# One-hot comparisons of a graph kernel issued for 16 nodes per VectorE operation instead of 8

**Profiler page.** How to read it: one execution, slowest core, us unless ns; L and a number is a source line. 1 busy time by engine, 2 the same in 40 slices (tenths; PEclk the granted TensorE clock), 3 DMA queues, 4 the chain that set the end, 5 groups by cost and what they waited for, 6 DMA issues and landing times. The chain is left out here.

```text
span 2025.2 us, 43537 instructions
## 1 busy us (share of the span) xinstructions
PE 1815.4 (90%) x16004; PEld 1608.0 (79%) x16004; DVE 1507.8 (74%) x3137; ACT 1396.4 (69%) x2320; POOL 146.1 (7%) x129
## 2 busy tenths in 40 slices
PE   0665899999999999999994599999999999999998
PEld 0543789889888988988983499988888888888887
DVE  5958889889889988988978767655555555555554
ACT  5646978778777877877872377766666666666664
POOL 4773000000000000000003100000000000000000
PEclk9775999999999999999996699999999999999999
DMA  6552000000000000000032200000000000000000
GB/s 209 160 179 65 2 13 7 8 12 7 13 7 13 7 7 13 7 13 7 10 105 78 76 9 1 9 9 11 11 1 12 11 1 11 11 12 1 11 11 11
DMA packets 46468, 58.82 MB, mean 29 GB/s; under 512 B 4215, under 2 KB 42159, under 8 KB 46284
## 3 DMA queue, kind: packets, MB, share of 16 engines
q1 hardware_dynamic: 40684, 39.59, 6.3%
q0 software_dynamic: 5600, 16.44, 2.6%
HBM read 43.10 MB, written 12.92 MB: 28 GB/s over the span
## 5 line engine op out<-in xcount | busy, mean ns | idle before, releaser
L907 PE MATMUL psum<-vring,counts_t 128*128 128x258 f16 x4802 | 664.3, 278 | 64.0 <-issue 34.4
L907 PEld LDWEIGHTS psum<-vring,counts_t 128*128 128x128 bf16 x4802 | 442.6, 99 | 129.8 <-issue 43.3
L1494 DVE TENSOR_TENSOR h_lo<-relu_out,h_hi 128x512 fp32r<-128x512 f32 (+1 forms) x416 | 274.1, 660 | 353.4 <-ACT h_hi L761 351.8
L759 ACT ACTIVATE relu_out<-psum,bn_cols 128x512 f32<-128x512 f32 (+1 forms) x416 | 315.0, 757 | 291.2 <-PE psum L991 283.5
L672 ACT ACTIVATE counts<-psum 128x392 bf16<-128x392 f32 x800 | 384.2, 497 | 176.4 <-PE psum L882 165.6
L1339 DVE TENSOR_TENSOR acc<-acc,psum 128x516 f32<-128x516 f32 (+1 forms) x700 | 431.7, 618 | 84.8 <-PE psum L907 81.2
L688 ACT ACTIVATE counts_t<-psum,p_round 128x896 bf16<-128x896 bf16 x350 | 352.5, 1007 | 14.9 <-PE psum L891 13.7
L761 ACT ACTIVATE h_hi<-psum,bn_cols 128x512 fp32r<-128x512 f32 (+1 forms) x416 | 312.4, 751 | 0.0
L882 PE MATMUL psum<-hot_hi,hot_lo 128*128 128x98 bf16 x3200 | 262.0, 210 | 16.0 <-ACT counts L672 11.2
L1326 DVE TENSOR_TENSOR hot_lo<-wide_lo,iota_lo 128x1024 bf16<-128x1024 bf16 x400 | 271.6, 683 | 2.9 <-PE psum L882 2.9
L882 PEld LDWEIGHTS psum<-hot_hi,hot_lo 128*128 128x128 bf16 x3200 | 216.2, 99 | 44.9 <-ACT counts L672 12.0
(11 more groups left out here) (163 smaller groups left out, 1941.8 us busy)
## 6 DMA issues: line engine op xcount, KB each, us to landing
values_scratch<-vs SPq DMA_DIRECT2D x7, 906.5 KB, 5.1
x_sb<-in_x_dram SPq DMA_DIRECT2D x7, 896.0 KB, 9.5
x_again<-in_x_dram SPq DMA_DIRECT2D x7, 896.0 KB, 5.2
vring<-values_scratch SPq DMA_DIRECT2D x24, 258.0 KB, 2.9
out_dram<-acc SPq DMA_DIRECT2D x10, 512.0 KB, 2.9
w_stage<-in_L_ffn_W_dram SPq DMA_DIRECT2D x4, 1024.0 KB, 11.2
w_stage<-in_L_ffn_Wo_dram SPq DMA_DIRECT2D x2, 1024.0 KB, 7.7
out_dram<-acc SPq DMA_DIRECT2D x3, 384.0 KB, 2.9
```

What stands on the lines that cost most here:

```text
L759: act.activation(relu_out[layer][m][:, 0:n * P], psum[:, 2 * layer + m, 0:n * P], ACT.Relu, bias=shift, scale=scale)
L907: last = pe.matmul(psum[:, 4 + 2 * (slot % 2) + r, 0:VW], counts_t[par][tile][:, hi * P:(hi + 1) * P], vring[par][:, tile, half * VW:(half ...
L1494: dve.tensor_tensor(h[1][:, m, 0:n * P], relu_out[l][m][:, 0:n * P], h[0][:, m, 0:n * P].bitcast(f32), ALU.subtract).then_inc(h_ready[l], 1)
```

**Starting point.**

| | us |
|---|---|
| median of 3 runs | 2028.68 (2028.09 to 2031.71) |
| the profiled execution's own time | 2026.84 |
| its span | 2025.2 |
| whole span: TensorE, VectorE, ScalarE busy | 1815.4, 1507.8, 1396.4 |
| 250 to 950 us: TensorE, VectorE, ScalarE busy | 664.67, 642.41, 548.91 |
| 250 to 950 us: TensorE idle at issue, before L907 | 34.4 |
| 250 to 950 us: VectorE idle, waiting for TensorE, before L1339 | 55.7 |

**Task.**

```python
def _L0_gnn_ref(x, edge_index, W1, b1, W2, b2):
    row, col = (edge_index[0], edge_index[1])
    neigh = x[col]
    h = jax.nn.relu(neigh @ W1 + b1)
    w = jax.nn.sigmoid(h @ W2 + b2)
    num = jax.ops.segment_sum(neigh * w, row, num_segments=N_NODES)
    den = jax.ops.segment_sum(w, row, num_segments=N_NODES)
    return jnp.where(den > 0, num / jnp.maximum(den, 1e-12), 0.0)

x = x + _L0_gnn_ref(_layernorm(x), stack([src, dst]), ...)
x = x + _L0_ffn_ref(_layernorm(x)[None], ...)[0]   # 8 experts, 3 layers each, softmax routing
```

**Modification.** A group of 16 list columns had four comparisons: the columns 0 to 7 and 8 to 15 of `hot_lo`, and the same of `hot_hi`. It now has two, each over all 16 columns. The operations per round fall from 32 to 16. They are still spread over the 28 slots by the same formula, so they now fall behind the slots 1, 3, 5 and 6 of every seven. Buffers, waits and signals are per group as they were.

```diff
-HOT_OPS = 4
+HOT_OPS = 2
...
             def hot(b, par, op):
-                g, kind, half = op // HOT_OPS, op % HOT_OPS // 2, op % 2
+                g, kind = op // HOT_OPS, op % HOT_OPS
...
-                n, c0 = CG // 2, half * (CG // 2)
-                last = dve.tensor_tensor(out_[g % RING][:, c0:c0 + n, :].rearrange("p c (m r) -> p c m r", r=SUB),
-                                         src[par][:, g * CG + c0:g * CG + c0 + n, :].unsqueeze(2).broadcast_to([P, n, w // SUB, SUB]),
-                                         iota[:, 0:w].rearrange("p (m r) -> p m r", r=SUB).unsqueeze(1).broadcast_to([P, n, w // SUB, SUB]),
+                last = dve.tensor_tensor(out_[g % RING][:, :, :].rearrange("p c (m r) -> p c m r", r=SUB),
+                                         src[par][:, g * CG:(g + 1) * CG, :].unsqueeze(2).broadcast_to([P, CG, w // SUB, SUB]),
+                                         iota[:, 0:w].rearrange("p (m r) -> p m r", r=SUB).unsqueeze(1).broadcast_to([P, CG, w // SUB, SUB]),
                                          ALU.is_equal)
```

**Estimate beforehand.** TensorE was taken to set the pace, with VectorE close behind. Late drains over 23 rounds, a little absorbed at round boundaries, gave +21 us, less 1 us before the rounds, +20 us: 2048 us, range 2034 to 2056.

**After the run.** Run time went up by 1.3%.

| | before | after |
|---|---|---|
| median, us | 2028.38 (4 runs, 2026.72 to 2031.71) | 2053.65 (4 runs, 2052.08 to 2057.81) |
| span of the profiled execution, us | 2025.2 | 2050.4 |
| granted TensorE clock, mean | 0.948 | 0.949 |

The ratio is 1.0126, with a 95% interval of 1.0106 to 1.0145: the change made the kernel slower by 25 us.

What follows compares the result with a forecast made beforehand.

Steps and rivals of the forecast that it cites:

- That TensorE bounds the rounds and the saved VectorE time brings nothing: Between 250 and 950 us TensorE is busy 664.67 of 700 us; 27 us less VectorE work lies off the path.
- The cost of a merged operation, and what a pair saves: VectorE's comparisons: merged ones last about 1218 and 984 ns, each pair saving some 70 ns, over 400 pairs.
- The delay worked out slot by slot: TensorE's sums in a round's 28 slots: late by 0.41, 0.23, 0.29 and 0.18 us, 1.1 per round against about 0.1.
- That a little would be absorbed at round boundaries: Between the 23 rounds: a little of the drain delays is absorbed, leaving +21 us.
- The gain in the comparisons before the first round: Before the rounds: only these first comparisons are awaited by TensorE, so merging them gains 1 us.
- The rival: In the rounds: queue lag or VectorE catching up removes delays, 2026 us; chances: faster 0.06, within 0.2% 0.14.

**Why the prediction was right.**

Forecast were 2048 us in a range of 2034 to 2056; measured were 2053.65 against 2028.38 us.

**The main cause.** A drain is VectorE's `take_sum`; until it has run, TensorE may not write to that pair of banks again. VectorE's comparisons now come in blocks of 1219 and 984 ns instead of 683 and 566 ns, and four of the 16 blocks of a round (those behind the slots 1, 5, 12 and 17) make VectorE late for a drain that has only about 0.3 us to spare. TensorE starts the sums of slots 4, 8, 16 and 20 late by 0.34, 0.25, 0.29 and 0.19 us, 1.07 us per round against 0.08 before; over 23 rounds that is 22.8 of the 25.95 us by which the rounds grew. With these four blocks issued one slot earlier, and all 16 merged operations per round kept, the kernel took 2026.4 us against 2025.9 for the kernel before (ratio 0.9999).

- **That TensorE bounds the rounds and the saved VectorE time brings nothing: right.** VectorE's busy time fell by 21.9 us, from 1507.8 to 1485.9, and turned into idle time of VectorE. With the four blocks moved it is just as low, at 1488.4 us, and the time equals the kernel before's: less VectorE work is worth nothing measurable here. The forecast of 27 us less work was a little high.
- **The cost of a merged operation, and what a pair saves: right.** 1218 and 984 ns were worked out from the two lengths of before, 1219 and 984 measured; 70 ns per pair were forecast as the saving. The Trainium skill ("VectorE: DVE Perf Modes", the section on the TRN2 errata) says that the fixed cost is paid once per instruction, and advises tiles of 512 elements or more to spread it. The trace agrees that there is a fixed part (683 ns for 1024 elements and 1219 for 2048 leave 147 ns), but both lengths were above 512 elements already, and back to back two small ones cost 1.20 us from start to start and one merged one 1.13: only 0.07 us per pair was to be saved.
- **The delay worked out slot by slot: right in place and in size.** 0.41, 0.23, 0.29 and 0.18 us were forecast. Over all rounds 0.34, 0.25, 0.29 and 0.19 were found, and 0.42, 0.24, 0.29 and 0.18 in the eleven rounds between those that begin with a stop of TensorE.
- **That a little would be absorbed at round boundaries: wrong, and the largest mis-sized term.** The forecast took 1.0 us more per round times 23, 23 us, down to 21. The rounds cost 25.95 us more. In ten rounds TensorE stops for more than 3 us at the start, and in most of them it then runs some of its first sums at the lower clock (a granted clock of 0.50, 1.2 GHz, where it was read). There slot 4's delay is partly absorbed (0.23 us on average against 0.42), and the four slots come to 22.8 us in all. But the stops and slow stretches themselves cost 2.3 us more than in the trace of before, and 0.8 us lay in very small amounts elsewhere. Why the stops were longer stays open. This term is the 5 us between the forecast of 20 and the measured 25.
- **The gain in the comparisons before the first round: not shown.** 1 us was forecast, and the first sums did start 0.8 us earlier, at 226.13 instead of 226.91. But the first comparison had already started 0.5 us earlier (180.25 instead of 180.77), before anything that the change touches. From the first comparison to the first sums it is 45.9 against 46.1 us, a gain of 0.3, and with the same merged operations and four of them moved it is 46.3, no gain. The agreement with 1 us is luck.
- **The rival, that VectorE catches up between blocks so that the delays vanish: wrong.** VectorE does catch up, and then idles 87.3 instead of 55.7 us between 250 and 950 us, waiting for TensorE. But with two pairs of banks, time won after a late drain does not undo TensorE's delay.

A long operation as such is harmless. With operations of 8 nodes only, but two in a row wherever the merged kernel has one, the kernel took 2057.7 us (ratio 1.0151), no better than the changed one. With only the 800-element comparisons merged it took 2039.0 us, and the delays at drains stood before slots 16 and 20 alone.

**What to carry to other kernels.**

An engine that both does bulk work and empties a double buffer for the bound engine has two budgets: its work per round, and the longest block that it may put in front of a drain. Before operations are merged, take from the timeline, for each kind of slot, the time from the end of the bound engine's writing to its next use of the same buffer, less the drain; here that was 1.0 - 0.7 = 0.3 us in the tightest slot, and a mean load under 100% said nothing about it. If a merge is wanted, choose the slots for the long blocks by hand: a formula that spreads them evenly fell on the tight slots, and moving four of 16 by one slot was worth the whole 25 us.

**What was not expected of the hardware.**

The forecast did not reckon with what TensorE does at the start of a round. In ten of the rounds, every second one, TensorE stops at issue for 3.2 to 3.9 us. In most of them some of the sums behind the stop then take 1.9 us for eight instead of 1.06; where the clock was read, it was 0.50 (1.2 GHz) over these sums and 1.00 behind them. How long this lasts differs from round to round and from trace to trace. Over the first four slots of the ten rounds together, stops included, the changed kernel lost 2.3 us more than the kernel before, the one with only the 800-element comparisons merged 3.2 and the one with small comparisons in pairs 4.8. With one trace of each kernel, it is open how much of that belongs to the change. A comparison by slot tells it from a late drain; the total time does not.

The other point the forecast had right: it took about 70 ns per pair as the saving. VectorE's fixed cost per operation is about half hidden when the next operation is already queued. From 683 and 1219 ns for 1024 and 2048 elements it is about 147 ns, yet merging saved only 0.07 us of start-to-start time per pair, because a queued operation started about 0.08 us before the one in front had ended (a 683 ns comparison at 676.13, the next operation at 676.73).
